# Where the token scatters of a mixture-of-experts layer stand in GpSimd's program

## The edit

`scatter` now takes a batch and issues the 8 indirect DMAs of its four tiles, in the same order as before and behind the same four waits. In GpSimd's program of batch 5, tiles 0 to 7 are scattered in place of 0 to 5; in batch 6, none ahead of `max_parts(7, 0)` in place of 6 to 9, and behind it tiles 8 to 15 in place of 10 to 15; in batch 7, tiles 16 to 19 as before. Tiles 20 to 31 follow after the attention, as before.

```diff
-        def scatter(e, k, first, last):
-
-            for i in range(first, last):
-                g = next(g for g, (a, c) in GROUP0.items() if a <= i < c)
-                k.wait_ge("pos", g)
-                k.wait_ge("gates", g)
-                k.wait_ge("htok", i // 4)
-                k.wait_ge("xs0", i // 4)
+        def scatter(e, k, b):
+
+            g = next(g for g, (a, c) in GROUP0.items() if a <= 4 * b < c)
+            k.wait_ge("pos", g)
+            k.wait_ge("gates", g)
+            k.wait_ge("htok", b)
+            k.wait_ge("xs0", b)
+            for i in range(4 * b, 4 * b + 4):
                 for x in range(2):
                     e.indirect_dma_start(out=xs[:, :], out_offset=bass.IndirectOffsetOnAxis(ap=pos[:, x, i:i + 1], axis=0),
                                          in_=HT[:, i, :], in_offset=None).then_inc(*k.pool_dma("scatter", i))
...
                     wsplit(b + 1)
-                    if b == 6:
-                        scatter(e, k, 6, 10)
                     if b + 1 < NB:
                         max_parts(b + 1, 0)
                     if b + 3 < NB:
                         pool_ln(e, k, "a", b + 3)
                         z(b + 3)
-                    if b == 5:
-                        scatter(e, k, 0, 6)
-                    if b == 6:
-                        scatter(e, k, 10, 16)
-                    if b == 7:
-                        scatter(e, k, 16, 20)
+                    if b >= NB - 3:
+                        scatter(e, k, 2 * (b - 5))
+                    if b in (5, 6):
+                        scatter(e, k, 2 * (b - 5) + 1)
...
                 pool_ln(e, k, "f", NB - 1)
                 pool_hidden(e, k, NB - 1)
-                scatter(e, k, 20, NT)
+                for b in (5, 6, 7):
+                    scatter(e, k, b)
```

## The computation

```python
h = _layernorm(x) * (1 + ca) + sa
x = x + ga * attention(h)              # 16 heads of 8, softmax over 512 keys
h = _layernorm(x) * (1 + cb) + sb
# feed-forward of layer 0: one shared expert, and the best 2 of 8 experts for every token
probs = softmax(h @ w_router.T); vals, idx = top_k(probs, 2); gates = one_hot(idx) weighted by vals
acc = gelu(h @ Ws1.T + bs1) @ Ws2.T + bs2
y_e = gelu(h @ W1[e].T + b1[e]) @ W2[e].T + b2[e]
x = x + gb * SCALE * (acc + sum_e gates[e] * y_e)
# layer 1: a selective state-space model, then another feed-forward part with experts
```

## Baseline

| | before |
|---|---|
| median of 3 runs | 1053.89 us (1048.29 to 1055.21) |
| profiled execution, its own time | 1053.89 us |
| profiled execution, span | 1052.1 us |
| mean granted TensorE clock | 0.89 of full speed |
| TensorE matmul busy | 848.2 us, 81% |
| VectorE busy | 737.9 us, 70% |
| ScalarE busy | 630.4 us, 60% |
| GpSimd busy | 531.3 us, 51% |
| scatters (line 509) on GpSimd | 64, 62.6 us busy, idle ahead of them 45.3 us |

### One profiled run, no edit

How to read it: one execution, slowest core, us unless ns; L and a number is a source line. 1 busy time by engine, 2 the same in 40 slices (tenths; PEclk the granted TensorE clock), 3 DMA queues, 4 the chain that set the end, 5 groups by cost and what they waited for, 6 DMA issues and landing times.

```text
span 1052.1 us, 14144 instructions
## 1 busy us (share of the span) xinstructions
PE 848.2 (81%) x4604; PEld 469.9 (45%) x4604; DVE 737.9 (70%) x1564; ACT 630.4 (60%) x1098; POOL 531.3 (51%) x824
## 2 busy tenths in 40 slices
PE   5569999999999887787879999999426359876995
PEld 4312222222222222212457877777415237765774
DVE  5488888888888876562458777777388666755672
ACT  1128778777777665567456777777236425454662
POOL 3253463727272645625353077776688735542221
PEclk9569999999999998988689999999756768998997
DMA  6374646455554462203115166665330000000000
GB/s 203 81 176 130 151 125 142 129 137 144 122 155 112 131 153 87 92 11 105 40 42 173 62 239 242 242 243 180 106 142 1 0 0 1 1 11 11 11 21 30
DMA packets 44308, 109.98 MB, mean 105 GB/s; under 512 B 7422, under 2 KB 20222, under 8 KB 38726
## 3 DMA queue, kind: packets, MB, share of 16 engines
q1 hardware_dynamic: 38172, 96.75, 30.9%
q0 software_dynamic: 4992, 10.36, 2.9%
q10 hardware_dynamic: 1072, 1.98, 0.7%
HBM read 57.65 MB, written 51.03 MB: 103 GB/s over the span
## 4 chain that ended last, share of the span: by engine, by line
PE 48%; DVE 18%; POOL 13%; issue 10%; ACT 8%; DMA 2%; another core or an unknown queue 1%; ACTq 0%; POOLq 0%; DVEq 0%
PE PS L1035 12%; PE PS L1024 8%; POOL yd L1226 8%; PE PS L1008 5%; DVE mx L861 4%; ACT E L782 2%; DVE cb L2143 2%; PE PS L318 2%; PE PS L320 2%; PE PS L319 2%; DVE XC L1758 2%; PE PS L990 2%; ACT ov L788 1%; PE PS L979 1%
## 5 line engine op out<-in xcount | busy, mean ns | idle before, releaser
L861 DVE TENSOR_REDUCE mx<-PS 128x2 f32<-128x1024 f32 x256 | 305.7, 1221 | 100.4 <-PE PS L1008 90.3
L782 ACT ACTIVATE E<-PS 128x512 f32<-128x512 f32 x512 | 277.6, 600 | 101.4 <-PE PS L1024 84.5
L1024 PE MATMUL PS<-Q,K 51*128 51x512 bf16 x512 | 168.3, 402 | 17.1 <-issue 11.2
L1035 PE MATMUL PS<-E,V 128*9 128x512 f32 x1024 | 143.6, 636 | 20.5 <-ACT ov L788 19.9
L1008 PE MATMUL PS<-K,Q 48*128 48x512 bf16 x512 | 140.9, 408 | 23.1 <-DVE mx L861 20.3
L1226 POOL DMA_INDIRECT yd<-yt,goes x92 | 96.5, 1049 | 37.3 <-issue 22.6
L1024 PEld LDWEIGHTS PS<-Q,K 51*128 51x128 bf16 x512 | 37.0, 95 | 173.1 <-ACT E L782 92.0
L1379 DVE TENSOR_TENSOR Gl<-Gf,Gh 128x512 fp32r<-128x512 f32 x116 | 81.3, 702 | 30.3 <-ACT Gh L1260 27.9
L509 POOL DMA_INDIRECT xs<-HT,pos x64 | 62.6, 979 | 45.3 <-issue 28.9
L1254 ACT ACTIVATE Gf<-PS,WR 128x512 f32<-128x512 f32 x92 | 63.3, 688 | 35.9 <-PE PS L320 25.0
L655 POOL CAST mh<-mx 128x32 bf16<-128x32 f32 x16 | 3.4, 210 | 139.7 <-DVE mx L861 139.7
(11 more groups left out here) (400 smaller groups left out, 1956.4 us busy)
## 6 DMA issues: line engine op xcount, KB each, us to landing
WR<-wsd SPq DMA_DIRECT2D x23, 1028.0 KB
xs<-zero SPq DMA_DIRECT2D x8, 2112.0 KB
wsd<-wsp SPq DMA_DIRECT2D x8, 1024.0 KB
Q<-dqk SPq DMA_DIRECT2D x16, 384.0 KB, 5.6
HT<-xs SPq DMA_DIRECT2D x23, 264.0 KB
dqk<-SPL SPq DMA_DIRECT2D x30, 192.0 KB, 2.8
K<-dqk SPq DMA_DIRECT2D x15, 384.0 KB, 8.4
stage<-in_w SPq DMA_DIRECT2D x9, 516.0 KB
```

Source lines behind the costliest of these rows:

```text
L782: e.activation(E[:, m % 4, n % 4], PS[:, bank["exp", n], :], ACT.Exp).then_inc(*k.inc("exp", n))
L861: e.tensor_reduce(mx[:, 2 * s % 96:2 * s % 96 + 2], PS[:, o:o + 2, :], AX.X, ALU.max, negate=True).then_inc(*k.inc("max", s))
L1024: e.matmul(PS[:, o, :], K[r, b % 3, h // 2, kt * P:(kt + 1) * P], Q[r, b % 3, h // 2, :], start=True, stop=True).then_inc(*k.inc("exp_mm", n))
L1035: p = e.matmul(PS[32 * j:32 * j + 9, PVB, :], V[:, b % 3, kt, 4 * g + j, :], E[:, m % 4, j, :], start=(kt == 0), stop=(kt == 3))
```

## Measured

The kernel now needs 0.52% more time.

| | before | after |
|---|---|---|
| median, 20 runs each | 1053.49 us (1046.76 to 1058.12) | 1058.94 us (1052.80 to 1064.87) |
| ratio after / before | | 1.0052, 95% interval 1.0033 to 1.0072 |
| span of the profiled execution | 1052.1 us | 1056.3 us |
| first scatter to first scatter of batch 7 | 384.36 to 486.32: 102.0 us | 382.32 to 490.38: 108.1 us |
| granted clock over that stretch | 0.90 | 0.84 |

The account below looks back on a forecast made before the run. TensorE and ScalarE were taken to set the time in batches 5 to 7. Between about 3 us saved and no change, it took 1053.9 - 1.9 = 1052 us, with 1045 to 1061 us to hold 8 times in 10.

Parts of the forecast that it names:

- GpSimd's own side: GpSimd: four more scatters delay its next step about 5.0 us, at no cost, as it sat idle 6.89 and 17.19 us.
- the scatters stall the other engines: Chain of waits near each group's end: TensorE, ScalarE or VectorE wait with no shown cause, 3.66, 2.84 and 3.95 us.
- the sum: Stalls over the groups of batches 5 and 6: about 3 us saved if per group, nothing if per scatter.
- the likeliest case between: Stalls partly per group, partly per scatter, some gain given back by later waits: 1.9 us saved, 1052 us.
- its strongest case on the other side: Both groups of 16 stall for 5.42 us plus 3.95 us each: 8.3 us more, 1062 us, just under 1% slower.

## Afterwards

### Why the prediction missed

Two terms first. The stretch is the time from the first scatter to the first scatter of batch 7, 102.0 us before and 108.1 us after. A stall is a piece of the chain of waits in which TensorE, ScalarE or VectorE wait and the profile has no cause for it.

**GpSimd's own side was right.** The prediction held that four more scatters at the end of a group, 5.0 us, would vanish in the idle time of GpSimd's next step, the splitting of the row maxima. After the change those steps still sat idle for 5.11 and 16.33 us, until VectorE released them.

**That the scatters stall the other engines was right**, and so was where to look for it, in the chain of waits.

**The step that failed is the sum.** The prediction took a stall either as belonging to a group, and then two groups in place of three would save 3 us, or to the number of scatters, and then nothing would change; it put the likeliest case between, at a gain of 1.9 us and 1052 us. The measured change is a loss of 5.5 us, to 1058.94 us: within the range given, 1045 to 1061 us, but on the other side of the time before. The price of a group is neither fixed nor in proportion. It is small for 8 scatters in a row, at most 3.8 us in any profile, and then rises: from 3.66 us of stalls at the first group of 12 to 10.0 us at the group of 16, 6.3 us for four scatters that take 5.0 us to issue. Over all profiles the groups of 12 had 3.7 to 8.6 us and those of 16 had 7.5 to 11.5 us, so the step from 12 to 16 is known only roughly. **The main cause of the slower time is the length of the two groups of 16**: the stalls there in the chain came to 10.0 and 7.5 us, against 11.5 us for the groups of 12, 8 and 12 together. A pause of 4.4 us in the middle of each group of 16, with the scatters and their order unchanged, took the stalls down to 5.3 us and the stretch from 108.1 to 99.4 us, and the kernel to 1053.7 us where the one before took 1058.8 us beside it (ratio 0.9967, 0.9929 to 1.0005, against 1.0052 without the pause). One group of 20 in place of the second group of 12 and the group of 8 made the stretch 6.2 us longer than before; one group of 16 in batch 5 alone made it 2.1 us longer.

**A smaller share may have another cause.** With the groups of 12, 8 and 12 kept and 4.4 us of other GpSimd work behind each group of 12, the kernel took 0.41% more than before in one timing (0.07% to 0.74%) and 0.23% in another (0.04% less to 0.50% more). Whether that is the later GpSimd work, and whether such a share is in the 0.52% of the change, isn't shown; with the pause GpSimd had just as much more to do, and the kernel was faster than the kernel after.

**The rows could have told.** A group of 16 behind the attention stood in the kernel before with a piece of 5.42 us and right behind it, in the chain of waits (start, duration, what), this one:

```profile
544.95 3.57 another core or an unknown queue
```

Together that is 9.0 us, far above a group of 12. The prediction read the first piece alone and used it for its strongest case on the other side, 8.3 us more or 1062 us, which has the sign that came true, and 2.8 us too much. The three stalls that it used also began late in their groups, about when the tenth, the eighth and the ninth scatter went out: 396.34, 430.11 and 446.07 us against group starts of 384.36, 421.56 and 435.90 us. If a stall begins only there and lasts until the group is over, long groups are dear, and a merge of groups is a loss. In other profiles stalls began with about the sixth scatter, so this is no sharp limit.

**The clock came on top.** After the stalls TensorE ran at its lower level, 1.2 GHz, for more of the time: the granted clock over the stretch was 0.84 in place of 0.90, and TensorE was busy for 83.5 us in place of 80.6 with nearly the same matmuls. The same matmul of 51x512 stands in the trace after with 0.38 us ahead of the first stall and with 0.60 us behind it. It is most likely no separate cause, since here the lower level follows the stalls, and with the pause the clock was 0.90 again. "TensorE: Matmul & The Clock Gate" in the Trainium skill, section "What's actually happening", describes the same two levels and their tie to recent activity; the trace agrees (0.38 and 0.60 us).

**Part of the loss was given back and lost again.** From the first scatter of batch 7 to the first step of the phase behind the attention, the kernel before took 30.5 us at a clock of 0.67, the kernel after 27.2 us at 0.81. Later, in the routed experts, the profile after falls behind again by about as much. Profiles of different kernels differ by several us there, so no cause is named for it.

**What isn't known** is the path on which a scatter holds up TensorE's matmuls or the signals that they send. Row size is out: with rows of 64 bytes in place of 528 the stretch stayed long, 109.3 us in the one profile of it. Other transfers are out too, and so is the loading of instructions at that time: from 393 to 406 us, around the first stalls of the kernel after, the DMA view (queue, kind: packets, MB, share of 16 engines) has one line, that of the scatters:

```profile
q0 software_dynamic: 281, 0.58, 13.2%
```

"DMA: Bandwidth & Descriptors" in the Trainium skill, section "SWDGE vs HWDGE vs iDMA", says that for a DMA of GpSimd software builds a pair of descriptors for each operation and puts them in rings in SBUF. That would fit a price by number, and a scatter took 0.96 us of GpSimd with either row size; no run here tests it. "Trainium Architecture — The Big Picture" in the Trainium skill, section "What this means for kernel authors", holds that the engines' side of SBUF and the DMA side can't contend. The runs here show that TensorE's chain can all the same be held up by scatters; whether that happens at SBUF isn't shown.

### What to carry to other kernels

Try breaking a long series of indirect DMAs into groups of about eight, with some microseconds of other GpSimd work between, even where GpSimd has slack for all of them at once; here the pauses, the one length and place that was tried, took the kernel from 0.5% above the kernel before to 0.3% below it (0.7% below to 0.05% above). When a chain of waits has pieces with no shown cause, line them up against what every other engine did at that time and against its count since the last pause: groups of several sizes, each in more than one profile, show whether a price is linear. An engine off the critical path isn't harmless because its own later steps have slack.

### What was not expected of the hardware

TensorE, ScalarE and VectorE all come nearly to a stop under a long series of scatters, though none is shown to wait for GpSimd and the DMA engines are idle for most of the time (DMA share 0.15). With 56 in a row TensorE's busy share went from 96% (15.12 of 15.80 us) to 15% (2.32 of 16.00 us). In the groups of 12 and more in the attention the first stall set in between about the sixth and the eleventh scatter, 6 to 13 us after the first, and a pause of 4.4 us behind the eighth shortened the stalls from 10.0 us to 1.1 us in the first group and from 7.5 us to 4.2 us in the second. The rate at which GpSimd issues, one per 1.26 us, never changed meanwhile in those groups, so nothing on GpSimd's own rows betrays it.
